# Patch embedding of a vision tower: three single-pass products with the weights standing, in place of full-precision products with the patches standing

**Profiler page.** How to read it: one execution, slowest core, us unless ns; L and a number is a source line. 1 busy time by engine, 2 the same in 40 slices (tenths; PEclk the granted TensorE clock), 3 DMA queues, 4 the chain that set the end, 5 groups by cost and what they waited for, 6 DMA issues and landing times.

```text
span 1008.1 us, 32965 instructions
## 1 busy us (share of the span) xinstructions
PE 991.3 (98%) x12601; PEld 935.6 (93%) x12601; DVE 713.8 (71%) x2229; ACT 708.7 (70%) x1525; POOL 227.1 (23%) x255
## 2 busy tenths in 40 slices
PE   7999999999999999999999999998999999999998
PEld 5899999999999999999999999987999999999997
DVE  2666666666666666666667777766788888888886
ACT  2676676677667667667667766775688888888885
POOL 3323233332223332323333222351000000000000
PEclk9999999999999999999999999999899999999999
DMA  9735424433441433243323430001011111111111
GB/s 178 126 80 107 86 63 89 86 71 63 88 86 37 83 76 72 50 85 80 73 46 71 80 68 13 13 12 29 17 49 42 40 48 48 34 45 48 44 36 51
DMA packets 120897, 63.35 MB, mean 63 GB/s; under 512 B 97179, under 2 KB 120504, under 8 KB 120760
## 3 DMA queue, kind: packets, MB, share of 16 engines
q1 hardware_dynamic: 120360, 60.88, 28.9%
q10 hardware_dynamic: 400, 0.56, 0.2%
HBM read 48.58 MB, written 12.85 MB: 61 GB/s over the span
## 4 chain that ended last, share of the span: by engine, by line
PE 95%; DVE 2%; ACT 1%; DMA 1%; SPq 1%; issue 1%; POOL 0%; DVEq 0%; ACTq 0%
PE bank L854 13%; PE bank L801 10%; PE bank L803 10%; PE bank L802 10%; PE bank L985 8%; PE bank L841 6%; PE s_ps L914 5%; PE bank L942 5%; PE bank L1110 4%; PE bank L927 4%; PE bank L901 3%; PE s_ps L801 2%; PE s_ps L803 2%; PE s_ps L802 2%; PE bank L902 2%; PE bank L903 2%
## 5 line engine op out<-in xcount | busy, mean ns | idle before, releaser
L741 ACT ACTIVATE g<-bank,b_col 128x392 f32<-128x392 f32 x256 | 150.4, 588 | 57.7 <-PE bank L803 48.5
L531 POOL TENSOR_TENSOR sm<-sm,smax 128x512 f32<-128x512 f32 x98 | 100.2, 1042 | 381.9 <-DVE smax L1229 381.9
L1422 DVE TENSOR_TENSOR g_lo<-g,g_hi 128x392 fp32r<-128x392 f32 x192 | 108.4, 565 | 54.3 <-ACT g_hi L749 51.5
L665 ACT ACTIVATE pT<-bank 128x512 f32<-128x512 f32 x98 | 58.4, 596 | 116.8 <-PE bank L927 116.8
L854 PE MATMUL bank<-twT,xT 128*128 128x128 f32 x1176 | 139.6, 275 | 0.3 <-ACT xT L619 0.3
L854 PEld LDWEIGHTS bank<-twT,xT 128*128 128x128 f32 x1176 | 135.3, 192 | 0.7 <-issue 0.7
L643 ACT ACTIVATE qk<-bank 128x512 f32<-128x512 f32 x196 | 113.3, 594 | 12.5 <-PE bank L803 1.4
L538 POOL TENSOR_TENSOR pe_<-pe_,sinv 128x512 f32<-128x512 f32 x98 | 100.2, 1042 | 91.1 <-DVE sinv L1235 91.1
L801 PE MATMUL bank<-zT_hi,qk_hi 128*128 128x256 f32 x392 | 114.7, 293 | 0.7 <-DVE zT_lo L1294 0.7
L803 PE MATMUL bank<-zT_lo,qk_hi 128*128 128x256 f32 x392 | 110.7, 282 | 0.0
L802 PE MATMUL bank<-zT_hi,qk_lo 128*128 128x256 f32 x392 | 110.6, 282 | 0.0
(11 more groups left out here) (163 smaller groups left out, 2355.7 us busy)
## 6 DMA issues: line engine op xcount, KB each, us to landing
xbuf<-in_x SPq DMA_DIRECT2D x78, 448.0 KB, 5.0
h_dram<-h SPq DMA_DIRECT2D x98, 64.0 KB, 2.1
h_in<-h_dram SPq DMA_DIRECT2D x64, 98.0 KB
out<-o_sb SPq DMA_DIRECT2D x63, 98.0 KB
xbuf<-in_x SPq DMA_DIRECT2D x6, 256.0 KB, 6.7
xbuf<-in_x SPq DMA_DIRECT2D x6, 192.0 KB, 6.0
w_raw<-in_L_ffn_W SPq DMA_DIRECT2D x2, 511.5 KB
w_raw<-in_L_ffn_W SPq DMA_DIRECT2D x2, 448.0 KB
```

What stands on the lines that cost most here:

```text
L531: pool.tensor_tensor(sm[:, e, :, :], sm[:, e, :, :], smax[:, e, :].unsqueeze(2).to_broadcast([P, HEADS, IMAGES]), ALU.subtract).then_inc(s ...
L741: act.activation(g[:, ring(j, s, halves, 4), :], bank[ring(j, s, halves, 3)][:, 0:PT], ACT.Gelu, bias=b1_col[:, t:t + 1]).then_inc(gelu_do ...
L1422: dve.tensor_tensor(g_lo[:, b, :], g[:, b, :], g_hi[:, b, :].bitcast(F32), ALU.subtract).then_inc(g_ready, 1)
```

**Old kernel.**

| what | us |
|---|---|
| time, median of three runs | 1013.15 |
| the profiled execution's own time | 1011.18 |
| its span | 1008.1 |
| TensorE busy in the span | 991.3 (98%) |
| VectorE busy | 713.8 (71%) |
| ScalarE busy | 708.7 (70%) |
| GpSimd busy | 227.1 (23%) |
| TensorE's share of the chain that ended last | 95% |
| embedding products (L854), busy in all 49 steps | 139.6 |
| copies of the turned patches (L619), 196 of them | 85.6 |

**Computes.**

```python
# x: 64 images of 3 x 224 x 224, float32; patches of 16 x 16 -> 196 places per image, 768 values each
patches = x.reshape(64, 3, 14, 16, 14, 16).transpose(0, 2, 4, 1, 3, 5).reshape(64, 196, 768)
h = einsum("bsk,ek->bse", patches, tok_w) + tok_b            # the embedding, 128 wide
z = layernorm(h)
q, k, v = z @ Wq.T, z @ Wkv.T ...                            # 8 heads of 64
# attention runs over the 64 images, separately at each place, causal
h = h + softmax(mask(q k / 8)) v @ Wo.T
z2 = layernorm(h)
w = gate(z2.mean(over places) @ router_w.T)                  # needs every place of an image
h = h + sum_e w[b, e] * (gelu(z2 @ W1[e] + b1[e]) @ W2[e] + b2[e])
```

**Patch.** The token weights and the turned patches are each split into a float32r part and the rest (`tw_hi`, `tw_lo`, `xT_hi`, `xT_lo`). The weights now stand in TensorE, the patches of both tiles stream past as 256 columns, and three products are added: 18 matrix products in a step where there were 12 of float32 (24 instructions). The result comes out with the features on the partitions, so ScalarE copies it to `hT`, TensorE turns it back (two transposes) after the first quarter of the keys, and VectorE adds the bias from there. VectorE makes `xT_lo` in four subtractions a step. On TensorE the second tile's patches are turned right behind the values, ahead of the output projection, and `turn_z` comes behind that projection. The sums over places for the gate are taken in half rows, one a step over more steps, instead of whole rows. The second layer norm's last operation moves from the end of VectorE's step into the middle of the next. The loads of x and the save of h1 are issued in another order, behind the product of probabilities and values. Transposes whose results are not used are added in the serial stretch of the gate.

```diff
+                act.activation(xT_hi[:, 3 * h:3 * h + 3, e, :], xT_ps[e][h]..., ACT.Copy).then_inc(xT_done, 1)
+            def take_h(m):
+                act.wait_ge(proj_ready, m.count(1, 1))
+                until(act, hb_ready, m.count(1, 0))
+                act.activation(hT[:, :, :], h_ps[:, :].rearrange("p (e t) -> p e t", t=P), ACT.Copy).then_inc(hT_done, 1)
...
-            def project(m, e):
-                for h in range(HALVES):
-                    pe.wait_ge(xT_done, m.count(4, 2 * e + h + 1))
-                    for k in range(h * KT // 2, (h + 1) * KT // 2):
-                        mm = pe.matmul(h_ps[:, e * D:(e + 1) * D], xT[:, e, k, :], twT[:, k, :],
-                                       start=(k == 0), stop=(k == KT - 1))
+            def project(m):
+                def product(k, w, xs):
+                    return pe.matmul(h_ps[:, :], w[:, k, :], xs[:, k, :, :].rearrange("p e t -> p (e t)"), ...)
+                for h in range(HALVES):
+                    pe.wait_ge(xT_done, m.count(4, 2 + h + 1))
+                    for k in range(h * KT // 2, (h + 1) * KT // 2):
+                        product(k, tw_hi, xT_hi)
+                for k in range(KT):
+                    product(k, tw_lo, xT_hi)
+                for h in range(HALVES):
+                    pe.wait_ge(xT_lo_done, m.count(4, 2 + h + 1))
+                    for k in range(h * KT // 2, (h + 1) * KT // 2):
+                        mm = product(k, tw_hi, xT_lo)
                 mm.then_inc(proj_ready, 1)
+            def turn_h(m):
+                pe.wait_ge(hT_done, m.count(1, 1))
+                until(pe, h0_done, m.count(2, 0))
+                for e in range(2):
+                    mm = pe.transpose(hb_ps[:, e * P:(e + 1) * P], hT[:, e, :], ident[:, :])
+                mm.then_inc(hb_ready, 1)
...
     # TensorE's step
                     values(n, 1)
-                if key.real() and not key.first():
-                    turn_z(key)
+                if emb.real():
+                    turn_x(emb, 1, 0)
+                    turn_x(emb, 1, 1)
                 if prev.real():
                     attend(prev, 0)
                     attend(prev, 1)
-                if emb.real():
-                    turn_x(emb, 1, 0)
-                    turn_x(emb, 1, 1)
+                if key.real() and not key.first():
+                    turn_z(key)
...
                         keys(key, i)
+                        if i == 0 and emb.real():
+                            turn_h(emb)
     # VectorE
+            def split_x(m, e, h):
+                until(dve, proj_ready, m.count(1, 0))
+                dve.wait_ge(xT_done, m.count(4, 2 * e + h + 1))
+                k = slice(3 * h, 3 * h + 3)
+                dve.tensor_tensor(xT_lo[:, k, e, :], xT_ps[e][h]..., xT_hi[:, k, e, :].bitcast(F32),
+                                  ALU.subtract).then_inc(xT_lo_done, 1)
     # VectorE's step, in its new order (middle of the stage):
+    #   split_x(emb, 0, 0), mask 0, split_x(emb, 0, 1), maximum 0, mask 1, maximum 1, finish_z2(last),
+    #   [half-row sum], add_attention(prev), sum_and_invert 0, split_x(emb, 1, 0), split_x(emb, 1, 1),
+    #   zT_lo, sum_and_invert 1, statistics of prev, add_bias(emb), statistics of emb, pack x 4, finish_z
     # SyncE's step
+                    sp.wait_ge(pv_ready, n.count(1, 0))      # and packed, then loads 0, 2, 4; save_h1; loads 1, 3, 5
     # TensorE between the first stage and the MLP
+            idle_turns(5, acc(0))
             pe.wait_ge(route_vec, 13)
...
+            idle_turns(1, acc(0))
             pe.wait_ge(route_vec, 14)
...
+            idle_turns(2, acc(0))
             pe.wait_ge(route_vec, 16)
```

More of the change, by code:

```diff
@@ L58 @@
 HALVES = 2
-SUMS = GRID
+SUMS = 2 * GRID - 2
+EARLY_SUMS = DUOS - 1 - (SUMS - 2)
 EARLY = 4
@@ L190, in build @@
         tok_bias = sb("tok_bias", [P, D], at=one)
-        twT = sb("twT", [P, KT, D], at=one)
+        tw_hi = sb("tw_hi", [P, KT, D], F32R, at=one)
+        tw_lo = sb("tw_lo", [P, KT, D], F32R, at=one)
         qk_hi = sb("qk_hi", [P, 2, PAIRS, D], F32R, at=one)
@@ L196, in build @@
         mask = sb("mask", [P, HEADS, IMAGES], at=one)
-        xT = sb("xT", [P, 2, KT, P], at=one)
+        xT_hi = sb("xT_hi", [P, KT, 2, P], F32R, at=one)
+        xT_lo = sb("xT_lo", [P, KT, 2, P], F32R, at=one)
+        hT = sb("hT", [P, 2, P], at=one)
         h0 = sb("h0", [P, HALF_W, D], at=one)
@@ L252, in build @@
         z_ps, z2_ps, t_ps = bank[4], bank[5], bank[6]
+        hb_ps = bank[4][:, 2 * P:4 * P]
         w_ps = [bank[5], bank[6], bank[5]]
@@ L264, in build @@
         xT_ready, xT_done = sem("xT_ready"), sem("xT_done")
-        proj_ready, h0_done = sem("proj_ready"), sem("h0_done")
+        tw_split, xT_lo_done = sem("tw_split"), sem("xT_lo_done")
+        proj_ready, hT_done, hb_ready, h0_done = sem("proj_ready"), sem("hT_done"), sem("hb_ready"), sem("h0_done")
         stats_done = [sem("stats1_done"), sem("stats2_done")]
@@ L442, in step @@
                 if n.plus(-1).real():
+                    sp.wait_ge(pv_ready, n.count(1, 0))
+                if n.plus(-1).real() and n.plus(2).real():
+                    sp.wait_ge(packed, n.plus(2).count(4, 4))
+                load_for(n.plus(2), 0)
+                load_for(n.plus(1), 2)
+                load_for(n, 4)
+                if n.plus(-1).real():
                     save_h1(n.plus(-1))
-                a = n.plus(3)
                 load_for(n.plus(2), 1)
@@ L448, in step @@
                 load_mlp(n.k)
[L449 to L453, removed]
             steps(sp, step)
@@ L598, in _ @@
                 act.wait_ge(prep_pe, i + 1)
-                act.activation(twT[:, 3 * i:3 * i + 3, :], bank[i][:, 0:3 * P].rearrange("p (k e) -> p k e", e=D),
+                act.activation(tw_hi[:, 3 * i:3 * i + 3, :], bank[i][:, 0:3 * P].rearrange("p (k e) -> p k e", e=D),
                                ACT.Copy).then_inc(prep_ev, 1)
@@ L617, in take_x @@
                 act.wait_ge(xT_ready, m.count(4, 2 * e + h + 1))
-                until(act, proj_ready, m.count(2, e - 1))
-                act.activation(xT[:, e, 3 * h:3 * h + 3, :], xT_ps[e][h][:, 0:3 * P].rearrange("p (k t) -> p k t", t=P),
+                until(act, proj_ready, m.count(1, 0))
+                act.activation(xT_hi[:, 3 * h:3 * h + 3, e, :], xT_ps[e][h][:, 0:3 * P].rearrange("p (k t) -> p k t", t=P),
                                ACT.Copy).then_inc(xT_done, 1)
+            def take_h(m):
+                act.wait_ge(proj_ready, m.count(1, 1))
+                until(act, hb_ready, m.count(1, 0))
+                act.activation(hT[:, :, :], h_ps[:, :].rearrange("p (e t) -> p e t", t=P), ACT.Copy).then_inc(hT_done, 1)
             def take_v(n, a):
@@ L683, in step @@
                     exponent(n, 0)
-                if key.real() and not key.first():
-                    take_z(key)
-                if n.real():
-                    exponent(n, 1)
                 if emb.real() and not n.first():
@@ L690, in step @@
                     take_x(emb, 1, 1)
+                if n.real():
+                    exponent(n, 1)
+                if key.real() and not key.first():
+                    take_z(key)
                 if key.first():
@@ L695, in step @@
                     take_z2(last)
+                if emb.real():
+                    take_h(emb)
                 if n.real():
@@ L814, in _ @@
                 pe.matmul(bank[3][:, :], ident[:, :], mask[:, :, :].rearrange("p h k -> p (h k)"), start=True, stop=True)
-            pe.wait_ge(prep_ev, 2)
+            pe.wait_ge(tw_split, 2)
             def turn_weights(k):
@@ L836, in turn_x @@
                 if e == 0:
-                    until(pe, xT_done, m.count(4, h - 3))
+                    until(pe, xT_lo_done, m.count(4, h - 3))
                     until(pe, kq_done, m.count(4, h - 7))
+                elif m.plus(-3).real():
+                    pe.wait_ge(oT_done, m.count(2, h - 5))
                 for k in range(3):
@@ L843, in turn_x @@
                 mm.then_inc(xT_ready, 1)
-            def project(m, e):
[L847 to L850, removed]
+            def project(m):
+                until(pe, hT_done, m.count(1, 0))
+                if m.plus(-3).real():
+                    pe.wait_ge(h1_done, m.count(2, -4))
+                def product(k, w, xs):
+                    return pe.matmul(h_ps[:, :], w[:, k, :], xs[:, k, :, :].rearrange("p e t -> p (e t)"),
+                                     start=(k == 0 and w is tw_hi and xs is xT_hi), stop=(k == KT - 1 and xs is xT_lo))
                 for h in range(HALVES):
-                    pe.wait_ge(xT_done, m.count(4, 2 * e + h + 1))
+                    pe.wait_ge(xT_done, m.count(4, 2 + h + 1))
                     for k in range(h * KT // 2, (h + 1) * KT // 2):
-                        mm = pe.matmul(h_ps[:, e * D:(e + 1) * D], xT[:, e, k, :], twT[:, k, :],
```

(79 more changed lines are left out.)

**Forecast.** TensorE was taken to bound the first stage, at 13.56 us a step. Saving 15 us over 49 steps, less 4 for waiting and filling, plus 2 from the clock, gave about 13 us: 1000 us, range 994 to 1011 us.

**Effect.** The edit cost 0.73% of the run time.

| what | before | after |
|---|---|---|
| time, median of four runs each, us | 1013.64 | 1021.31 (1019.01 to 1022.28) |
| ratio after to before, 95% interval | | 1.0073 [1.0053, 1.0092] |
| the profiled execution's span, us | 1008.1 | 1017.3 |
| middle step, start of the scores to the next | 13.56 | 13.68 |

The account below looks back on a forecast made before the run.

Parts of the forecast that it names:

- TensorE sets the pace of the first stage: First stage: TensorE sets the time, 13.56 us a step; shortening its own work shortens the step if nobody makes it wait.
- The new embedding and the turn of h together cost 0.31 us less a step: TensorE's step: 2.68 us of float32 out, about 2.15 us of products and 0.22 us of transposes in; about 13.25 us left.
- Moving the turns of x and z changes only their order: TensorE's order in a first-stage step: moving these turns was given no cost in time.
- VectorE's subtractions fit in, at up to 0.1 us of waiting in a step: VectorE, first stage: four subtractions, 0.5 us each, 2 us a step, mostly in idle time; waiting up to 3 us in all.
- The half-row sums fit into VectorE's idle time: VectorE: the half-row sums were claimed to fit into its idle time, with no time added.
- The rival for a slower kernel: First stage: VectorE's fixed order becomes the pace, step 13.8 us, kernel about 1025 us; chance of slower by over 0.3%: 0.10.
- Filling the pipeline: Start of the pipeline: weights split first and h detours over ScalarE, about 1 us more.
- clock, 2 us back: Around 700 us, where the granted clock fell to 0.74: added transposes may hold it up and give back 2 us.

**Why the prediction was wrong.**

The prediction was 1000 us; the kernel took 1021.3 us, 0.7% more than the one before (1013.6). The main cause is a wait of 0.43 us in every step of the first stage: TensorE stands still ahead of the new embedding until VectorE has read the attention's output out of the PSUM bank that both use. Over 46 steps that is 20 us, by this estimate nearly the whole distance between forecast and result. The wait comes from the new order of TensorE's work and not from the new embedding.

- **TensorE sets the pace of the first stage.** Right: it is 97% busy afterwards as well, and nearly every gap in it shows up in the step.
- **The new embedding and the turn of h together cost 0.31 us less a step.** Right, if the neighbour is counted with them. By starts, 2.22 us and 0.22 us took the place of 2.68 us, 0.24 us less, as the embedding was priced 0.07 us too low. But the two turns of z2 ahead of it count 0.14 us instead of 0.22 where nothing waits, so the three together are 0.32 us less. With half of the values and some turns of x moved to close the gaps, the step was 13.37 us up to 355 us and 13.50 behind it, where the prediction had 13.25 and the kernel before 13.56; that kernel took 1008.5 us against 1012.8. Of the 0.12 us between 13.25 and 13.37, the divided values and turns account for 0.11.
- **"Moving the turns of x and z changes only their order."** This is the step that failed, and it is the main cause: a wait that the prediction put at nothing. The embedding's first product waits for VectorE's two additions of the attention's output, since both use one bank of PSUM. In the kernel before, six turns of x (0.65 us) and the turn of z2 ran on TensorE in the meantime. In the new one the turns of x have gone ahead of the projection, and the remaining turns of z and z2 cover too little: from the turn of z2 to the first product it is 0.57 us instead of 0.14. The step comes to 13.68 us instead of 13.25. Three runs bear it out. The new order alone, put into the kernel before with its float32 embedding, took 1031.3 us against 1013.3, with the same 0.58 us ahead of its first product. An unused operation that delayed the additions by 0.21 us widened the gap by 0.19 us and raised the time by 9.5 us. And half of the values put behind the projection, with the wait left in, closed the gap and took 1013.1 us; it gained 8 us and not 20, as the turns of x then waited for ScalarE (0.84 us instead of 0.65) and the divided values took longer.
- **Why the order could not simply stay.** With the weights standing and both tiles streamed past together, the first product needs the second tile's patches as well; before, 1.34 us of the first tile's products covered their turning and copying. With the old order back, the new embedding took 1023.5 us: 0.37 us a step of waiting for ScalarE's copy of the patches and 0.16 for VectorE's mask took the place of the 0.43. So the form has a price in dependencies that the count of instructions does not show.
- **VectorE's subtractions fit in, at up to 0.1 us of waiting in a step.** In the kernel as changed this held: the third pass did not wait. They were priced at 0.5 us each; 0.37 us for 256 columns makes 0.56 for 384, and they took 0.54 us each, with starts 0.46 us apart in a row. But they leave VectorE 83% busy, and they use up the slack that other pieces need: with the old order the mask came late. What the prediction left out is that the two normalisations moved into the middle of the step would take 1.32 us instead of 0.60.
- **The half-row sums fit into VectorE's idle time.** In the kernel as changed they did. A sum takes 0.61 us, VectorE idles 0.63 us ahead of its additions in the steps without one, and the additions start as early against the turn of z2 with a sum (450.57 and 450.59) as without. As soon as the wait for the additions was hidden, though, the sums cost 0.12 us a step.
- **The rival for a slower kernel** was VectorE's order as the pace, with a step of 13.8 us. The outcome lies on its side, but the mechanism is another: VectorE's additions waited for TensorE's projection, and start 0.04 us behind its end; they did not wait for VectorE's other work. It is a round trip between the two engines.
- **Filling the pipeline, 1 us more; clock, 2 us back.** The first scores came 2.4 us later. The last two steps took 2.4 us more, with one wait of 2.45 us for the second layer norm, which was moved to the middle of VectorE's step and stands there behind the sums of the exponentials. Behind the last scores 3.0 us came back: the granted clock stayed at 1.00 where its mean had fallen to 0.74 and 0.92 in two stretches of 10 us. Without the unused transposes it fell to 0.83 for one such stretch, which cost 1.4 us; the time rose by 3 us, and the rest is not shown to be theirs, since two other falls in that execution occur with the transposes too.

Two things that the Trainium skill states bear on this. Its page "PSUM — Partial Sum Buffer", section "PSUM bank collisions raise a hardware error", has it that TensorE writing a bank while VectorE reads the same bank in the same quadrant of 32 partitions is an error, also where their addresses differ; so by that page the wait cannot be dropped, only hidden, or avoided with another bank. No run here took it away. "FP8 and Floating Point Precision" of the Trainium skill, section "TensorE Precision Notes", counts four passes for true float32. The trace is near that: a float32 product of 128 columns takes 0.22 us in two instructions, a float32r one of 256 columns 0.12, which is 0.06 for 128 and 3.7 times less. So three of the latter for two tiles cost 0.36 where float32 took 0.45.

What stays open: single steps of the first stage are longer than the others. In the kernel after, seven are longer by 0.3 to 0.7 us, all in the product of probabilities and values; in the kernel before, two are longer by 0.65 and 1.04 us, at the turn of z, and others by 0.2. Together they make about 1.3 us of the difference. In the case looked at, 63 of the product's 64 instructions had run when TensorE stood still for 0.44 us (from 183.87 to 184.30), and the kernel has no wait on a semaphore between these instructions; what held it was not found. The new order of the loads was not tried by itself.

**What to carry to other kernels.**

Where a piece of work is moved on the engine that sets the time, ask of each neighbour it leaves what wait it was covering: list the semaphores of the next instruction, and for each the last release and the work in between. Streaming two tiles past one set of weights saves instructions, but joins two dependencies into one; price the cover that the split form gave. And when "issue" stands in the profile at the same place in every step, look in the timeline for an engine that ends just before it: delaying that engine by a known amount settles it in one run.

**What the runs showed of the hardware.**

- A change between transposes in float32 and float32r products costs TensorE little: the last transposes count 0.14 us for two instead of 0.22, the first product behind them 0.20 instead of 0.12. That is the same 0.34 us. Three products of the values put between float32 products and transposes lengthened the values from 1.50 to 1.65 us and shortened the projection ahead of them from 1.79 to 1.71.
- Two engines in a round trip: from the end of TensorE's projection VectorE's additions start 0.04 us later, take 0.49 us, and TensorE's product starts 0.10 us after their end. In this kernel these 0.63 us must be covered by other work. The end of the projection is modelled; by starts alone, from the first turn behind the projection to the first product, it is 0.79 us, of which the turns of z and z2 cover 0.36.
- A pair of VectorE's normalisations of 128x128 took 1.32 us where GpSimd's subtraction of 128x512 ran at the same time, and 0.60 us where GpSimd was idle; the slow pair ended 0.08 us behind GpSimd's operation. The two were seen together, and no run separates them.
